# Cross-attention block: softmax denominators from half-sums of keys in four quarters of TensorE

**Profile.** How to read it: one execution, slowest core, us unless ns; L and a number is a source line. 1 busy time by engine, 2 the same in 40 slices (tenths; PEclk the granted TensorE clock), 3 DMA queues, 4 the chain that set the end, 5 groups by cost and what they waited for, 6 DMA issues and landing times.

```text
span 443.7 us, 7041 instructions
## 1 busy us (share of the span) xinstructions
PE 424.8 (96%) x2547; PEld 265.5 (60%) x2547; DVE 278.2 (63%) x404; ACT 309.8 (70%) x386; POOL 364.1 (82%) x251
## 2 busy tenths in 40 slices
PE   4999999999999999999999999999999999988993
PEld 4675666556566755656675665657666565744542
DVE  2867566565567556556665655667565656769666
ACT  3346787877878687787867878696777768756620
POOL 4608868999989988898889988898998997898644
PEclk9999999999999999999999999999999999989997
DMA  6630203010020202101030201202030100100011
GB/s 231 193 98 1 75 1 109 1 66 21 29 81 0 86 1 63 48 30 55 1 109 1 81 5 49 62 1 83 1 110 0 52 12 3 59 1 13 0 61 47
DMA packets 19374, 21.54 MB, mean 49 GB/s; under 512 B 3340, under 2 KB 16524, under 8 KB 19340
## 3 DMA queue, kind: packets, MB, share of 16 engines
q1 hardware_dynamic: 19052, 20.04, 14.2%
q10 hardware_dynamic: 288, 1.05, 0.7%
HBM read 19.79 MB, written 1.29 MB: 48 GB/s over the span
## 4 chain that ended last, share of the span: by engine, by line
PE 90%; DVE 4%; issue 2%; DMA 1%; ACT 1%; POOL 0%; POOLq 0%; SPq 0%; DVEq 0%; ACTq 0%
PE heads L610 25%; PE st L595 20%; PE aux L511 10%; PE aux L536 10%; PE aux L556 9%; PE aux L654 5%; PE heads L511 5%; PE aux L619 3%; DMA wqk_raw<-in_L_xattn_W_ks 1%; DVE piece L924 1%; PE st L578 1%; PE aux L502 1%; PE st L633 0%; PE st L631 0%; PE st L556 0%
## 5 line engine op out<-in xcount | busy, mean ns | idle before, releaser
L395 POOL TENSOR_TENSOR ksum<-ksum,probs 128x1024 f32<-128x1024 f32 x84 | 199.9, 2380 | 32.4 <-ACT probs L808 25.7
L808 ACT ACTIVATE probs<-st 128x1024 f32<-128x1024 f32 x128 | 124.4, 1024 | 73.1 <-PE st L595 70.2
L931 DVE TENSOR_REDUCE piece<-aux 128x1 f32<-128x512 f32 x114 | 74.6, 686 | 84.1 <-PE aux L556 84.1
L610 PE MATMUL heads<-probs,v 128*64 128x512 f32 x512 | 118.2, 600 | 0.0
L818 ACT ACTIVATE st<-seed 128x1024 f32<-128x1024 f32 x116 | 115.7, 1030 | 1.3 <-DMA seed<-maxima 1.3
L924 DVE TENSOR_REDUCE piece<-aux 128x2 f32<-128x1024 f32 x63 | 77.1, 1223 | 19.2 <-PE aux L556 19.2
L610 PEld LDWEIGHTS heads<-probs,v 128*64 128x64 f32 x512 | 33.4, 136 | 64.3 <-issue 48.5
L556 PE MATMUL aux<-k_hi,q_hi 64*128 64x512 f32 x240 | 54.1, 442 | 3.5 <-DVE negrow L969 1.7
L595 PE MATMUL st<-q_hi,k_hi 64*128 64x512 f32 x256 | 52.1, 397 | 0.0
L595 PE MATMUL st<-q_hi,k_lo 64*128 64x512 f32 x256 | 51.9, 394 | 0.0
L595 PE MATMUL st<-q_lo,k_hi 64*128 64x512 f32 x256 | 51.7, 393 | 0.0
(11 more groups left out here) (120 smaller groups left out, 643.3 us busy)
## 6 DMA issues: line engine op xcount, KB each, us to landing
seed<-maxima SPq DMA_DIRECT2D x15, 512.0 KB, 3.6
wqk_raw<-in_L_xattn_W_qs SPq DMA_DIRECT2D x16, 128.0 KB, 2.6
wqk_raw<-in_L_xattn_W_ks SPq DMA_DIRECT2D x16, 128.0 KB, 2.5
wv_raw<-in_L_xattn_W_vs SPq DMA_DIRECT2D x8, 256.0 KB, 4.0
wo_raw<-in_L_xattn_fc_w SPq DMA_DIRECT2D x16, 128.0 KB, 2.0
ctx_raw<-in_ctx SPq DMA_DIRECT2D x3, 512.0 KB, 6.6
y<-in_x ACTq DMA_DIRECT2D x1, 512.0 KB, 3.8
ctx_raw<-in_ctx ACTq DMA_DIRECT2D x1, 512.0 KB, 5.7
```

The lines of the kernel that those rows point to most:

```text
L395: eng.tensor_tensor(ksum[n % 2][:, :, :], left[:, :, :], probs[c % 4][:, :, :], ALU.add).then_inc(ksum_done, 1)
L610: last = nc.tensor.matmul(heads[head * DH:(head + 1) * DH, :], v[n // 2 % 2][:, kt, at:at + DH], probs[c % 4][:, head, :], start=(kt == 0) ...
L808: nc.scalar.activation(probs[c % 4][:, :, :], st[c % 2][:, :].rearrange("p (h q) -> p h q", h=2), ACT.Exp).then_inc(exp_done, 1)
L931: nc.vector.tensor_reduce(piece[n % 2][:, half, head:head + 1, qt], sweep_bank(s, head), AX.X, ALU.max, negate=True).then_inc(piece_done, 1)
```

**Starting point.**

| | us | share of the span |
|---|---|---|
| median of 3 runs | 445.76 | |
| profiled execution | 445.48 | |
| its span | 443.7 | |
| TensorE matmul (PE) busy | 424.8 | 96% |
| GpSimd (POOL) busy | 364.1 | 82% |
| ScalarE (ACT) busy | 309.8 | 70% |
| VectorE (DVE) busy | 278.2 | 63% |
| chain that ended last, PE | | 90% |
| mean granted TensorE clock | 0.99 of full speed | |

**Computes.**

```python
B, Lq, _ = q.shape                       # q = x (2, 512, 256), k = v = ctx (2, 1024, 256)
qh = (q @ W_qs).reshape(B, Lq, 16, 64)
kh = (k @ W_ks).reshape(B, 1024, 16, 64)
vh = (v @ W_vs).reshape(B, 1024, 16, 64)
attn = softmax(einsum('bqhd,bkhd->bhqk', qh, kh) / 8)
out = einsum('bhqk,bkhd->bqhd', attn, vh).reshape(B, Lq, 1024)
x = out @ fc_w + fc_b + q
mu, var = mean(x), mean((x - mu)**2)     # over the last axis
return (x - mu) * rsqrt(var + 1e-5) * ln_g + ln_b
```

**Modification.** For phases 0 to 12 the two halves of the keys (partitions 0 to 63 and 64 to 127 of `ksum`) are brought side by side: four DMAs copy queries 0 to 255 of both halves to the lower partitions and queries 256 to 511 to the upper ones, in the part of `ctx_raw` that held the keys of the first batch. One VectorE reduction adds the two, and four matmuls of 64 partitions x 64 columns x 256 queries replace two of 128 x 64 x 512. They write two PSUM banks (0 and 2) in place of one, and ScalarE copies both with one operation. In those phases the order on TensorE changes: the first scores of run 2 come ahead of the left sweep. SyncE issues the four DMAs at the head of a phase's list, and `ksum` is released by them and no longer by the matmuls.

```diff
+FOLDED = PENULT - 1
-            order += [(("den", n - 1), SINGLE)]
+            order += [(("den", n - 1), OUTER if n - 1 < FOLDED else SINGLE)]
+        halves = ctx_raw[:, 0:QT, :].rearrange("p (s t) d -> p s (t d)", s=2)
+        folded = ctx_raw[:, QT:QT + 2, :]
+        def den_halves(n):
+            return [aux[:, at * 512:at * 512 + LQ // 2] for at in PLACE["den", n]]
+        def sums_used(n):
+            return (halves_in, 64 * (n + 1)) if n < FOLDED else (aux_done, USE["den", n] + 1)
 # SyncE
+            def part_sums(n):
+                eng.wait_ge(*summed(KT * n + KT - 1))
+                if n:
+                    eng.wait_ge(fold_done, n)
+                lower, upper = slice(0, DH), slice(DH, P)
+                first, second = slice(0, LQ // 2), slice(LQ // 2, LQ)
+                for to, queries, own, other in ((lower, first, lower, upper), (upper, second, upper, lower)):
+                    for i, keys in enumerate((own, other)):
+                        eng.dma_start(halves[to, i, :].rearrange("p (h q) -> p h q", h=2),
+                                      ksum[n % 2][keys, :, queries]).then_inc(halves_in, 16)
             for n in range(PHASES):
+                if 1 <= n <= FOLDED:
+                    part_sums(n - 1)
                 if n % 2 == 0 and n // 2 + 1 < GROUPS:
                     eng.wait_ge(wv_split, n // 2 + 1)
                     load_wv(n // 2 + 1)
 # GpSimd and VectorE, add_chunk
-                    eng.wait_ge(aux_done, USE["den", n - 2] + 1)
+                    eng.wait_ge(*sums_used(n - 2))
 # TensorE
             def denominators(n):
                 to = take(("den", n))
-                eng.wait_ge(*summed(KT * n + KT - 1))
-                for head in range(2):
-                    last = nc.tensor.matmul(to[head * DH:(head + 1) * DH, :], ones[:, :], ksum[n % 2][:, head, :],
-                                            start=True, stop=True)
+                if n < FOLDED:
+                    eng.wait_ge(fold_done, n + 1)
+                    for head in range(2):
+                        for half, half_to in enumerate(den_halves(n)):
+                            rows = slice(half * DH, (half + 1) * DH)
+                            last = nc.tensor.matmul(half_to[head * DH:(head + 1) * DH, :], ones[rows, :],
+                                                    folded[rows, head, :], start=True, stop=True)
+                else:
...
             def run(n, r):
                 c = KT * n + 2 * r
+                if r == 2 and 1 <= n <= FOLDED:
+                    scores(c)
                 for s in SWEEP_PLAN[n, "left", r]:
                     sweep(s)
-                scores(c)
+                if r != 2 or not 1 <= n <= FOLDED:
+                    scores(c)
 # ScalarE, keep_denominators
+                if n < FOLDED:
+                    both = aux[:, :].rearrange("p (j q) -> p j q", j=3)[:, PLACE["den", n][0]::2, 0:LQ // 2]
+                    nc.scalar.activation(den[:, :].rearrange("p (j q) -> p j q", j=2), both, ACT.Copy) \
+                        .then_inc(den_kept, 1)
 # VectorE
+            def fold_sums(n):
+                eng.wait_ge(halves_in, 64 * (n + 1))
+                if n:
+                    eng.wait_ge(aux_done, USE["den", n - 1] + 1)
+                nc.vector.tensor_reduce(folded[:, :, :].rearrange("p h q -> p (h q)"),
+                                        halves[:, :, :].rearrange("p s q -> p q s"),
+                                        AX.X, ALU.add).then_inc(fold_done, 1)
...
+                if 1 <= n <= FOLDED:
+                    fold_sums(n - 1)
                 if n == PENULT:
                     adds(2, 2)
```

More of the change, by code:

```diff
@@ L27 @@
 TURNS = CC + 2 * CC
-LEFT, RIGHT, EXTRA, SINGLE, HEADS = (1, 0), (1, 2), (0, 1), (2,), (3,)
+LEFT, RIGHT, EXTRA, OUTER, SINGLE, HEADS = (1, 0), (1, 2), (0, 1), (0, 2), (2,), (3,)
 LAST = PHASES - 1
 PENULT = LAST - 1
+FOLDED = PENULT - 1
 BEGUN = (0, 1, KT * PENULT + 2, KT * PENULT + 3) + tuple(range(KT * LAST, KT * PHASES))
@@ L236, in build @@
         ksum_done, ksum_last = sem("ksum_done"), sem("ksum_last")
+        halves_in, fold_done = sem("halves_in"), sem("fold_done")
         heads_done, heads_kept, den_kept = sem("heads_done"), sem("heads_kept"), sem("den_kept")
@@ L616, in denominators @@
                 to = take(("den", n))
-                eng.wait_ge(*summed(KT * n + KT - 1))
-                for head in range(2):
-                    last = nc.tensor.matmul(to[head * DH:(head + 1) * DH, :], ones[:, :], ksum[n % 2][:, head, :],
-                                            start=True, stop=True)
+                if n < FOLDED:
[6 more added lines that the diff above has]
+                else:
+                    eng.wait_ge(*summed(KT * n + KT - 1))
+                    for head in range(2):
+                        last = nc.tensor.matmul(to[head * DH:(head + 1) * DH, :], ones[:, :], ksum[n % 2][:, head, :],
+                                                start=True, stop=True)
                 last.then_inc(aux_done, 1)
@@ L792, in keep_denominators @@
                     eng.wait_ge(den_blocks, n)
-                nc.scalar.activation(den[:, :], bank(("den", n))[:, :], ACT.Copy).then_inc(den_kept, 1)
+                if n < FOLDED:
+                    both = aux[:, :].rearrange("p (j q) -> p j q", j=3)[:, PLACE["den", n][0]::2, 0:LQ // 2]
+                    nc.scalar.activation(den[:, :].rearrange("p (j q) -> p j q", j=2), both, ACT.Copy) \
+                        .then_inc(den_kept, 1)
+                else:
+                    nc.scalar.activation(den[:, :], bank(("den", n))[:, :], ACT.Copy).then_inc(den_kept, 1)
             def heads_hi(n):
```

**Outcome.** The edit cost 6.0% of the run time.

| | before | after |
|---|---|---|
| median (4 runs each) | 446.3 us | 473.85 us (469.35 to 475.58) |
| ratio, 95% interval | | 1.0597 [1.0563, 1.0632] |
| span of the profiled execution | 443.7 us | 473.8 us |
| TensorE matmul busy | 424.8 us (96%) | 433.5 us (92%) |
| GpSimd busy | 364.1 us (82%) | 364.0 us (77%) |

The change costs 27.5 us. The profiled execution of the changed kernel is the slowest of its four (475.58 us): its span is 30.1 us longer than the one before, where the medians differ by 27.5 us. GpSimd does the same work as before and TensorE hardly more; both wait longer. First GpSimd's timeline of the changed kernel (start, length, operation, idle time before it); the rows answer to the earlier trace rows.

What follows compares the result with a forecast made beforehand. TensorE, busy 96% of the span, was taken to bound the kernel's middle. Net 3.5 us for each of six pairs, 21 us with TensorE's saving swallowed, plus a little for start and end: 468 us, between 453 and 485.

Steps and rivals of the forecast that it cites:

- main step: SyncE's queue: value weights load behind wait and four transfers; GpSimd starts at 6 to 8 us, phase 3.8 to 5.8 us late.
- price per pair of phases: GpSimd's delay in a phase splitting value weights, less what the next returns: net about 3.5 us for each of six pairs.
- the time given back: Idle time in the phase between splits gives back 1.2 to 2 us, if its own late weights let it.
- The saving on the products: TensorE's products with ones, half the queries per matmul and four at once: 0.43 us in each of 13 phases, 5.6 us.
- Its rival: Transfers land early enough that GpSimd's delay never reaches TensorE; saving stands alone: 440 us; faster by over 1% given 0.05.

**Why the prediction was right in its main step and wrong in two terms.**

**The main cause, as forecast.** The kernel got 27.5 us slower because SyncE waits for the last sum of keys and issues four transfers ahead of the load of the value weights, which GpSimd needs next. The prediction said that GpSimd would begin its split 6 to 8 us after the last sum instead of 1.2 us and that the phase would take 29.3 to 31.3 us instead of 25.5; in the phase looked at it began after 6.5 us and the phase took 29.9 us. With nothing but that wait and those transfers added to the old kernel it took 473.3 us, beside 473.85 us for the whole change. With the loads put ahead of the transfers the changed kernel took 455.6 us, and with only the value weights ahead 455.0 us. The wait alone made no loss (447.1 us, the split begins 2.9 us after the last sum), and with a sixteenth of the bytes the loss stayed (472.6 us, the split begins after 5.65 us). What is left is the time in which SyncE issues the transfers, 2.6 us, on top of a wait that had already used up what GpSimd could spare. The prediction had 0.43 us for each of the four issues, and they took 0.64 us; the load landed in 3.8 us, not in more than 4.0 us, so the two errors set each other off. That it is the issuing was reached by taking away the wait's and the bytes' share: no run issued fewer transfers or fewer pieces. The Trainium skill, DMA: Bandwidth & Descriptors, section Issuing engines are not separate DMA queues, calls the time to initiate a DMA usually small beside the DMA itself. Here one issue takes 0.64 us where such a transfer lands in 2.4 us, and four in a row take 2.57 us.

**The price per pair of phases was too low: what failed is the time given back.** The prediction let each phase without value weights give back 1.2 to 2 us, if its own late weights let it, and so came to 3.5 us per pair and 21 us in all. They did not let it. Before, GpSimd was idle in such a phase three times, each time waiting for exponentials, for 2.88 us together (0.41, 1.26 and 1.21 us):

```profile
265.05 2.40 POOL L395 TENSOR_TENSOR ksum<-probs 128x1024 f32<-128x1024 f32 x1 [0.41 <-ACT probs L808]
270.64 4.87 POOL L395 TENSOR_TENSOR ksum<-ksum,probs 128x1024 f32<-128x1024 f32 x2 [1.26 <-ACT probs L808]
```

After, in two such phases, it had one wait only, for the query and key weights, which stand behind the same four transfers in SyncE's list:

```profile
228.64 2.58 SPq L334 DMA_DIRECT2D ctx_raw<-ksum  x4
234.33 0.61 POOL L386 CAST wqk_hi<-wqk_raw 128x512 fp32r<-128x512 f32 x1 [2.10 <-DMA wqk_raw<-in_L_xattn_W_ks]
283.40 3.76 SPq L334 DMA_DIRECT2D ctx_raw<-ksum  x4
290.28 0.61 POOL L386 CAST wqk_hi<-wqk_raw 128x512 fp32r<-128x512 f32 x1 [3.29 <-DMA wqk_raw<-in_L_xattn_W_ks]
```

The first of them took 24.9 us against 25.5 and gave back 0.6 us. In the second the four issues took 1.2 us longer, the wait was 1.2 us longer, and the phase took 26.1 us. In four of the five phases that lie between two splits this wait was 2.1 to 3.3 us, in the last 0.6 us, and together the five took 1.3 us more than before. The six phases with a split took 24.4 us more, 4.1 us each, as forecast (3.8 to 5.8 us) or a little less. The first of them lost most, 5.3 us, since GpSimd had no idle time in it before. The phase ahead of it added 1.7 us. From the last sum of phase 0 to that of phase 12 that makes 27.4 us (309.1 us before, 336.5 us after) where the prediction had 21. This is read from the profiled execution, the slowest of four (475.58 us); the median is 1.7 us lower, and the distance from 468 to 473.85 us is 5.9 us. That a phase can give the time back when the weights are there shows with the wait alone in the old kernel: a phase of 26.35 us with a split was followed by one of 24.69 us. No run left the value weights late and put the query and key weights ahead, so the size of their share stays read from the trace.

**The saving on the products was mis-sized, and a cost beside it was missed.** The prediction took 0.43 us per phase, 5.6 us in all, for the products with ones in four quarters. In the chain of waits they went from 0.86 to 0.59 us: 0.27 us per phase, 3.5 us in all. That the quarters do work side by side is shown by the same chain: as many columns as before, in eight matmul records of 256 instead of four of 512, pass in 0.59 us instead of 0.86. The Trainium skill says so too: TensorEngine Tiling (Array Packing), section The Solution, has the array as four independent tiles of 64x64. But since the products need a second bank, the left sweep was put behind the first scores, and the right sweep then waits for VectorE. The prediction did not look at this reordering at all. Alone, in the old kernel, it costs 7.3 us (454.3 us), twice what the products save. The changed kernel with the loads first (455.6 us) stands where that order alone stands (454.3 us). In the traces the smaller products do show there, with 26.0 us for a steady phase against 26.1 us, but the kernel has lost 2.2 us by the last sum of phase 1, and no gain is left that these runs can tell from nothing. Half of the 0.27 us goes again on the left sweep, which takes 0.38 us in the chain instead of 0.25; whether that is the bank that ScalarE's copy holds, and how much of the early loss is the wait of 1.2 us for the first reduction in phase 1, was not tried apart.

**What hid this miss** is that costs on two engines that take turns in setting the pace do not add. While GpSimd holds TensorE for 2.3 to 3.0 us in the phases with a split, half a microsecond more on TensorE changes little; 473.3 us with the transfers alone and 473.85 us with everything say so. The prediction had counted on the saving being swallowed in this way; that the cost of the order, which it had not seen, was swallowed too was luck. Its rival, the saving standing alone at 440 us, was out of reach even with the loads in the right place (455.6 us).

**What to carry to other kernels.**

Before a wait goes into a queue of transfers, look at everything behind it in that queue and at how soon after the awaited event each is needed; independent loads belong ahead of it (two loads moved up gave back 18.2 us). Before idle time is counted on to make up for a delay, ask whether the same delay reaches it by another way: here a second late load took the idle time of the next phase. Count the time of issuing as a cost of the queue: here 0.64 us for each of four transfers, with 128 KB and with 8 KB alike. When an order of instructions is changed to make room for a faster operation, cost the order by itself: here it took 7.3 us to make room for a saving of at most 3.5 us.

**What the runs showed of the hardware that was not expected.**

The time to issue one of these transfers did not depend on its bytes: 2.57 us for four of 128 KB, 2.56 us for four of 8 KB with the same number of pieces. It was not always the same, though: of the 52 issues in the changed kernel half took 0.61 us or less, but one took 1.81 us, and four in a row once took 3.76 us. What held them is open.

In the old kernel with wait and transfers added, TensorE's clock fell after its 2.74 us of idle time. The stretches 265.0 to 267.9, 270.7 to 274.3 and 275 to 278 us (length, busy times, granted clock, DMA share, GB/s):

```profile
265.00:267.90 2.90, 2.90 (x24) 2.42 (x20) 2.51 (x5) 2.37 (x4) 2.76 (x2) 1.00 0.30 105
270.70:274.30 3.60, 3.57 (x18) 3.45 (x18) 0.69 (x1) 0.60 (x1) 3.38 (x4) 0.61 0.11 36
275.00:278.00 3.00, 3.00 (x22) 1.74 (x20) 2.54 (x4) 2.27 (x3) 2.83 (x2) 1.00 0.00 0
```

At a mean of 0.61, most of that stretch ran at the lower level of 1.2 GHz: the first six matmuls of the output projection took 1.62 us, where they took 0.91 us before. The same stretch of the changed kernel, after 2.69 us of idle time:

```profile
272.30:274.80 2.50, 2.37 (x18) 2.21 (x19) 0.71 (x2) 0.60 (x1) 2.42 (x3) 1.00 0.10 25
```

Here the clock stayed at 2.4 GHz and the six took 0.94 us. Two nearly equal pauses, one with a drop and one without: the price of a pause is not its length alone. Within the changed kernel it is the same: after 2.77 us of idle time, at 161.58 us, the mean over 161.0 to 164.5 us was 0.60. The drops cost little in this trace, as GpSimd waited for exponentials in its last sums 0.26 to 0.30 us in the three phases with a drop and not at all in the other three with a split. Whether the clock makes the spread of the four runs (469.35 us at a mean of 0.991, 475.58 us at 0.98) is open, as only the slowest has a trace. The Trainium skill, TensorE: Matmul & The Clock Gate, section What's actually happening, has the slow clock as the default that activity releases; the return to 1.00 by 275 us agrees with it.
